# Four chained adapters in one kernel: w1 and the small rows loaded ahead of the bulk, and the lora matrix, wi and wo turned by VectorE in 32x32 blocks instead of by TensorE

## The chip, the cores and the metric

The kernel runs on one core of a Trainium2 chip. Times are microseconds of device time. The core has five engines with queues of their own that meet only at semaphores: TensorE (matmuls and, against an identity matrix, transposes), VectorE, ScalarE, GpSimd and SyncE, which issues most transfers. A timed run executes the whole kernel once; three such runs were made of the kernel before, and one more under the hardware profiler.

## The reference

Two batches of 1024 tokens of width 256 pass through four layers, each added to its input. Each batch picks its own weights by an index.

```
x = x + (x @ W0[subj].T + b0[subj])                                   # L0, 256x256
h = relu(x @ W1[lang] + b1[lang]);  a = x + h @ W2[lang] + b2[lang]   # L1, 256x64, 64x256
x = x + layernorm(x + a) * gamma[lang] + beta[lang]
h = gelu(x @ fc1.T + fc1_b)                                           # L2, 1024 hidden
x = x + concat(h @ fc2.T + fc2_b, h @ experts[exp].T + experts_b[exp])
h = relu(x @ wi.T + 2*(x @ cwi_a.T) @ cwi_b.T + 2*(x @ ewi_a[subj].T) @ ewi_b[subj].T)   # L3
x = x + h @ wo.T + 2*(h @ cwo_a.T) @ cwo_b.T + 2*(h @ ewo_a[subj].T) @ ewo_b[subj].T
```

All is float32. The lora factors have rank 16 (common) and 16 (chosen by the index).

## The kernel before

Tokens are worked in four tiles of 512 (two for each batch), with the features on the partitions. Every float32 product is made of three matmuls in a rounded format: a value is split into a high part (written by ScalarE as a rounding copy) and a low part (value minus high, by VectorE or GpSimd), and high*high + high*low + low*high are summed. So each weight has a `_hi` and a `_lo` tile, and each needs its turn first, since weights arrive with their output rows on the partitions.

The order of all work is one list, `PLAN`, made by `make_plan`; every engine walks it and does its own part of each stage. It begins with a prologue that is written out (tile 0 through L0 and L1), and then has 64 groups g = 0 to 63 for the eight phases of `PHASES`: L2 of tile 0, L2 of 1, L3 of 0, L2 of 2, L3 of 1, L2 of 3, L3 of 2, L3 of 3, eight groups each. Group g has six matmuls `up(g)` into `hid_ps`, the split of the hidden values (ScalarE writes `hid_hi` and `hid`, VectorE `hid_lo(g-1)`), stages put there by `put(g, name, arg)`, and six matmuls `down(g-2)` into `acc`. A phase's end has `res`, in which VectorE adds `acc` to the residual, on which the next phase's first `down` waits half by half.

Names that the change touches:
- w0, w1: the weights of L0 and L1. `w_fold` multiplies w1 by (w0 + 1), so that L1 can start from L0's input; `l1a` uses the result, `l0` uses w0. `w_fold` waits for `w1_raw` (`fold_loaded`). `b_fold` does the same for the bias.
- small rows: b0, b1 (in `b0_raw`), b0 and b2 (in `row_raw`), gamma, beta.
- pieces: raw halves of the big weights that rotate through five slots of `raw`. `w_plain` turns fc1, fc2 and w0 on TensorE into PSUM; `w_turn` does it for wi and wo, and there ScalarE copies the result back into the slot. `w_lora` multiplies the lora factors `la` (the A factors, three copies on 96 partitions) and `lb` (the B factors, turned) on TensorE and VectorE adds the turned raw weight; `w_split` splits the sum.
- `lora_a`: ScalarE rounds `la_raw` to `la`, GpSimd subtracts for its low part, then GpSimd copies `lb_raw` three times into `lb_rep`. `lora_b_wi`, `lora_b_wo`: TensorE turns `lb_rep`, ScalarE and VectorE write `lb` from PSUM.
- batch 0's first rows are issued from ScalarE's queue (`first_loads`) and GpSimd's (`row_loads`); everything else from SyncE's, in the order in which it is written.

Of the kernel before, what the change touches and what calls it, by code (L numbers as in the profile page):

```python
# [30 lines left out]
P = 128  # L31
# [8 lines left out]
RANK2 = 32  # L40
# [4 lines left out]
LAG = 2  # L45


def make_plan():
# [4 lines left out]
            ("w_hi", w0_), ("w_lo", w0_), ("w_plain", fc1_0), ("b0", 0), ("l1a", 0), ("b_fold", 0), ("w_adapt", 0), ("h1", 0),  # L53
# [22 lines left out]
    for at, name in ((1, "l1a"), (1, "h1"), (1, "h1_lo"), (2, "l0"), (2, "x1_copy"), (2, "l1b"), (3, "s"), (4, "stats"),  # L76
                     (5, "centre"), (5, "x2_tok"), (6, "ln_out"), (6, "x2_hi"), (7, "x2_lo"), (7, "x2")):
        put(at, name, 1)
    put(3, "lora_a", 0)
    for at, piece in ((3, "wi_0"), (8, "wi_1"), (12, "wo_0"), (14, "wo_1")):  # L80
        put(at, "w_turn", (0, piece))
    put(8, "lora_b_wi", 0)
    put(9, "lora_b_wo", 0)
    put(7, "w_adapt", 1)
    put(9, "b0", 1)
    put(10, "bias", 1)
    put(10, "w_diag", 1)
    put(11, "w_fold", 1)
    put(11, "w_fold_lo", 1)
    put(12, "b_fold", 1)  # L90
# [17 lines left out]
    for g in range(total + LAG + 2):  # L108
# [16 lines left out]
PAIR_STAGES = ("b0", "bias", "x_in", "w_plain", "w_fold", "b_fold", "l0", "l1a", "l1b", "ln_out", "lora_b_wi", "lora_b_wo",  # L125
               "w_turn", "w_lora", "out")
# [60 lines left out]
def build(nc, x, subj_idx, lang_idx, exp_idx, w0, b0, w1, b1, w2, b2, gamma, beta, fc1_w, fc1_b, fc2_w, fc2_b,  # L187
# [17 lines left out]
    with ExitStack() as ctx:  # L205
# [25 lines left out]
        lb_raw = sb("lb_raw", [P, 2, CHUNKS + K, R])  # L231
        lb_rep = sb("lb_rep", [P, CHUNKS + K, 3, 2, R])
# [68 lines left out]
        lb_copied = sem("lb_copied")  # L301
# [38 lines left out]
        LORA_LOADS = 16  # L340
        X_LOADS = {t: K * P // BLOCK if ("x_in", t) in BY_BLOCKS else 1 for t in range(TILES)}
        OUT_STORES = 16 * K * P // BLOCK

# [66 lines left out]
        def wait_released(pe, stage):  # L410
# [86 lines left out]
        def lora_loads(q, b, own, a_wi, a_wo, b_wi, b_wo):  # L497
# [16 lines left out]
        def _(sp):  # L514
# [12 lines left out]
            def load_piece(n):  # L527
# [10 lines left out]
                elif what in ("fc1", "wi"):  # L538
                    source = (fc1_w if what == "fc1" else wi)[int(half) * HALF:(int(half) + 1) * HALF, :]
# [8 lines left out]
                else:  # L548
                    sp.dma_start(slot.rearrange("p (c f) -> p c f", c=K),
                                 wo[:, int(half) * HALF:(int(half) + 1) * HALF].rearrange(  # L550
                                     "(c p) f -> p c f", p=P)).then_inc(done, 16)

            def load_lora(b):
                if b:
# [3 lines left out]
                    sp.wait_ge(lb_copied, 2 * b)  # L558
# [38 lines left out]
            for stage in PLAN:  # L597
# [665 lines left out]
```

## Time and profile before

| | us |
|---|---|
| median of 3 timed runs | 262.3 (261.46 to 263.69) |
| the profiled execution, time | 263.43 |
| its span (first to last instruction) | 261.7 |
| mean granted clock of TensorE | 0.967 |
| TensorE busy | 239.7 |
| VectorE, ScalarE, GpSimd busy | 130.4, 117.9, 44.4 |

The busy times overlap; only TensorE's is near the span. What matters then is which of TensorE's work can go, where it stands idle, and at which of its two clock levels (1.2 and 2.4 GHz; a granted clock of 0.50 is the lower) it works.

### The profile page before, as it was taken

To read this page: it belongs to the slowest core of one execution; us is meant where nothing else is said; L and a number is where in the kernel's file an instruction comes from. 1 tells how busy PE (TensorE), PEld (TensorE's weight loads), DVE (VectorE), ACT (ScalarE), POOL (GpSimd) and SP (SyncE) were. 2 spreads that over 40 slices of the span, in tenths; PEclk is the share of its full clock that TensorE was granted. 3 is DMA by queue.
4 is the path that set the end of the run, shared out by engine and by line. 5 is a ranking of instruction groups with operands and counts; after the bars stand their busy time and mean duration, and the time that the engine had idled before them with its cause. 6 is when DMAs were issued, how large, how long until landed. Compare 5 with 4: busy or idle time off the path is not lost.

```text
span 261.7 us, 3240 instructions
## 1 busy us (share of the span) xinstructions
PE 239.7 (92%) x1162; PEld 197.9 (76%) x1162; DVE 130.4 (50%) x214; ACT 117.9 (45%) x186; POOL 44.4 (17%) x40
## 2 busy tenths in 40 slices
PE   7089689997979899999999999999989999999994
PEld 7089668886857788888888888888868888888882
DVE  2113837297175267298456352974484454226222
ACT  2116478354935556531564553315735535112111
POOL 3312220081200214601006000010003333000000
PEclk9759979999979999999999999999999999999999
DMA  5749205822410110000005000000022000002202
GB/s 181 228 159 220 50 0 161 159 56 40 100 43 0 34 47 3 0 0 0 3 0 80 1 3 0 0 1 3 0 47 33 3 0 0 0 0 47 36 0 80
DMA packets 30985, 11.89 MB, mean 45 GB/s; under 512 B 23910, under 2 KB 29882, under 8 KB 30970
## 3 DMA queue, kind: packets, MB, share of 16 engines
q1 hardware_dynamic: 29634, 11.02, 18.2%
q10 hardware_dynamic: 1080, 0.66, 0.8%
q8 instruction: 9, 0.15, 0.2%
q14 instruction: 6, 0.05, 0.1%
q0 software_dynamic: 256, 0.01, 0.1%
HBM read 9.59 MB, written 2.10 MB: 45 GB/s over the span
## 4 chain that ended last, share of the span: by engine, by line
PE 75%; ACT 8%; DVE 6%; DMA 3%; POOL 2%; issue 1%; ACTq 1%; SPq 0%; POOLq 0%; DVEq 0%
PE hid_ps L636 11%; PE acc L636 11%; PE hid_ps L637 10%; PE hid_ps L638 10%; PE acc L638 10%; PE acc L637 10%; PE pairs L641 3%; DMA w_raw<-in_L_cond_W_dram 3%; DVE lb L1118 2%; ACT lb L973 2%; DVE x_tok L1104 1%; ACT hid_hi L996 1%; ACT hid L999 1%; POOL la L1187 1%; PE pairs L750 1%
## 5 line engine op out<-in xcount | busy, mean ns | idle before, releaser
L1001 ACT ACTIVATE hid_hi<-hid_ps 128x512 fp32r<-128x512 f32 x32 | 19.1, 597 | 59.3 <-PE hid_ps L638 59.3
L996 ACT ACTIVATE hid_hi<-hid_ps,bias 128x512 fp32r<-128x512 f32 x32 | 22.1, 690 | 39.3 <-PE hid_ps L638 39.0
L1139 DVE SCALAR_TENSOR_TENSOR hid_lo<-hid_ps,hid_hi 128x512 fp32r<-128x512 f32 x32 | 22.0, 686 | 32.5 <-ACT hid_hi L1001 32.5
L1022 DVE TENSOR_TENSOR hid_lo<-hid,hid_hi 128x512 fp32r<-128x512 f32 x32 | 23.4, 733 | 22.4 <-ACT hid L999 22.2
L636 PE MATMUL hid_ps<-res_hi,fc_hi 128*128 128x512 f32 x64 | 26.3, 411 | 1.3 <-DVE res_lo L1111 1.3
L636 PE MATMUL acc<-hid_hi,fc_hi 128*128 128x512 f32 x64 | 26.5, 414 | 1.1 <-DVE res L1156 1.1
L637 PE MATMUL hid_ps<-res_lo,fc_hi 128*128 128x512 f32 x64 | 26.0, 406 | 0.0
L638 PE MATMUL hid_ps<-res_hi,fc_lo 128*128 128x512 f32 x64 | 25.8, 404 | 0.0
L638 PE MATMUL acc<-hid_hi,fc_lo 128*128 128x512 f32 x64 | 25.8, 404 | 0.0
L637 PE MATMUL acc<-hid_lo,fc_hi 128*128 128x512 f32 x64 | 25.8, 403 | 0.0
L636 PE MATMUL acc<-hid_hi,wo_hi 128*128 128x512 f32 x64 | 25.8, 403 | 0.0
L636 PE MATMUL hid_ps<-res_hi,wi_hi 128*128 128x512 f32 x64 | 25.4, 397 | 0.0
L637 PE MATMUL acc<-hid_lo,wo_hi 128*128 128x512 f32 x64 | 25.4, 396 | 0.0
L638 PE MATMUL hid_ps<-res_hi,wi_lo 128*128 128x512 f32 x64 | 25.4, 396 | 0.0
L638 PE MATMUL acc<-hid_hi,wo_lo 128*128 128x512 f32 x64 | 25.4, 396 | 0.0
L637 PE MATMUL hid_ps<-res_lo,wi_hi 128*128 128x512 f32 x64 | 25.3, 396 | 0.0
L999 ACT ACTIVATE hid<-hid_ps,bias 128x512 f32<-128x512 f32 x32 | 21.9, 684 | 0.0
L1187 POOL TENSOR_TENSOR wi_lo<-merged,wi_hi 128x1024 fp32r<-128x1024 f32 x4 | 9.6, 2403 | 55.7 <-ACT wi_hi L985 55.7
L636 PEld LDWEIGHTS hid_ps<-res_hi,fc_hi 128*128 128x128 f32 x64 | 12.4, 194 | 4.4 <-issue 1.5
L1130 DVE TENSOR_TENSOR merged<-pairs,raw 128x1024 f32<-128x1024 f32 x8 | 9.8, 1224 | 11.7 <-PE pairs L732 7.5
L636 PEld LDWEIGHTS acc<-hid_hi,fc_hi 128*128 128x128 f32 x64 | 12.2, 191 | 3.9 <-issue 1.5
L638 PEld LDWEIGHTS hid_ps<-res_hi,fc_lo 128*128 128x128 f32 x64 | 12.5, 196 | 3.1
(151 smaller groups left out, 436.0 us busy)
## 6 DMA issues: line engine op xcount, KB each, us to landing
raw<-in_L_cond_fc_w_dram SPq DMA_DIRECT2D x3, 512.0 KB, 6.3
out_dram<-out_tok SPq DMA_DIRECT2D x24, 64.0 KB, 2.0
raw<-in_L_cond_wi_dram SPq DMA_DIRECT2D x2, 512.0 KB, 5.7
raw<-in_L_cond_wo_dram SPq DMA_DIRECT2D x2, 512.0 KB, 6.7
x_tok<-in_x_dram SPq DMA_DIRECT2D x16, 64.0 KB, 2.4
x_tok<-in_x_dram ACTq DMA_DIRECT2D x1, 512.0 KB, 3.4
raw<-in_L_cond_weight_dram SPq DMA_DIRECT2D x2, 256.0 KB, 3.6
x_tok<-in_x_dram SPq DMA_DIRECT2D x1, 512.0 KB, 7.5
```

Of the source, the lines that this page charges most:

```text
L636: mm(dst, w_hi, a_hi, start=start, stop=False)
L637: mm(dst, w_hi, a_lo, start=False, stop=False)
L638: return mm(dst, w_lo, a_hi, start=False, stop=stop)
L641: return nc.tensor.transpose(dst, source, ident[0:source.shape[0], 0:source.shape[0]])
L973: fn(lb[:, at:at + n * P].rearrange("r (p j) -> r j p", j=n), source[0:3 * RANK2, 0:n * P].rearrange("r (j p) -> r j p", j=n), ACT.Copy, s ...
L996: fn(dst, hid_ps[:, arg % 2], ACT.Gelu, bias=bias_fc1(j)).then_inc(hid_hi_s, 1)
L999: fn(hid[:, n % 2], hid_ps[:, arg % 2], ACT.Gelu, bias=bias_fc1(j)).then_inc(hid_full, 1)
L1001: fn(dst, hid_ps[:, arg % 2], ACT.Relu).then_inc(hid_hi_s, 1)
L1022: return v.tensor_tensor(lo, whole, hi.bitcast(F32), ALU.subtract)
L1130: v.tensor_tensor(merged[:, n % 2], source, raw[:, SLOT[(0, arg[1])]], ALU.add).then_inc(summed, 1)
L1139: v.scalar_tensor_tensor(out=hid_lo[:, s], in0=hid_ps[:, arg % 2], scalar=0.0, in1=hid_hi[:, s].bitcast(F32), op0=ALU.max, op1=ALU.subtrac ...
L1187: return g.tensor_tensor(lo, whole, hi.bitcast(F32), ALU.subtract)
```

## The change

1. Start. ScalarE reads one index instead of two and issues w1's two halves first, then b1 in one transfer. SyncE issues b0 (both places) right after w0, then w2 and b2. It issues fc1_0 only when w1 has landed; gamma, x tile 1, fc2_0, beta, fc1_1 follow. In the prologue fc1_0's turns stand behind `b_fold` instead of ahead of `b0` and `l1a`.
2. wi and wo. They are loaded so that each 32x32 block already stands where it belongs (8 transfers for a half of wi, 16 for a half of wo, in runs of 32 elements), and one VectorE transpose of 128x1024 turns the blocks in place. TensorE and ScalarE have no part in `w_turn` any more.
3. lora. `lb_raw` is loaded three times over in blocks (12 of now 24 transfers, in runs of 16 elements); VectorE turns it (`lora_t`), ScalarE rounds it, VectorE subtracts (`lora_b`). `lora_a`'s low part moves from GpSimd to VectorE. `lb_rep` is gone.
4. Order. Statistics of tile 1 stand a group earlier, batch 1's small stages at groups 5 to 8 instead of 7 to 12, batch 1's lora matrix at 25 to 28 instead of 25, 40, 41; batch 1's small loads go out right behind wi_0 instead of in the walk of the list.

```diff
+WI_WO_AT = (6, "wi_0"), (11, "wi_1"), (12, "wo_0"), (14, "wo_1")
...
-            ("w_hi", w0_), ("w_lo", w0_), ("w_plain", fc1_0), ("b0", 0), ("l1a", 0), ("b_fold", 0), ("w_adapt", 0), ("h1", 0),
+            ("w_hi", w0_), ("w_lo", w0_), ("b0", 0), ("l1a", 0), ("b_fold", 0), ("w_plain", fc1_0), ("w_adapt", 0), ("h1", 0),
...
-    put(8, "lora_b_wi", 0)
-    put(9, "lora_b_wo", 0)
+    for batch, at in ((0, (2, 8, 10)), (1, (25, 27, 28))):
+        for n, name in enumerate(("lora_a", "lora_t", "lora_b")):
+            put(at[n], name, batch)
+    for at, name in ((5, "b0"), (5, "bias"), (6, "w_diag"), (7, "w_adapt"), (7, "w_fold"), (8, "w_fold_lo"), (8, "b_fold")):
+        put(at, name, 1)
...
-            q.dma_start(lb_raw[:, own, 0:CHUNKS, :], b_wi.rearrange("(p j) r -> p j r", j=CHUNKS)).then_inc(lora_loaded[b], 16)
-            q.dma_start(lb_raw[:, own, CHUNKS:CHUNKS + K, :], b_wo.rearrange("(p j) r -> p j r", j=K)).then_inc(lora_loaded[b], 16)
+                blocks = lb_raw[rep * RANK2:(rep + 1) * RANK2].rearrange("p (n r) -> p n r", r=RANK2)[:, :, own * R:(own + 1) * R]
+                q.dma_start(blocks[:, 0:F // RANK2], b_wi.rearrange("(n p) r -> p n r", p=RANK2)).then_inc(lora_loaded[b], 16)
+                q.dma_start(blocks[:, F // RANK2:], b_wo.rearrange("(n p) r -> p n r", p=RANK2)).then_inc(lora_loaded[b], 16)
...
+                    source = source.rearrange("(b r) (k a c) -> k a r b c", r=BLOCK, k=across, c=BLOCK)
+                    parts = slot.rearrange("p (k b c) -> p k b c", k=across, c=BLOCK)
+                    for k in range(across):
+                        for a in range(P // BLOCK):
+                            sp.dma_start(parts[a * BLOCK:(a + 1) * BLOCK, k], source[k, a]).then_inc(done, 16)
...
+            sp.wait_ge(fold_loaded[0], 16 * 2)
+            load_piece(PIECE_NO[(0, "fc1_0")])
...
+                elif name == "lora_a":
+                    dve.wait_ge(la_hi, arg + 1)
+                    low = slice(2 * RANK2, 3 * RANK2)
+                    subtract_high(la[low], la_raw[low], la[low]).then_inc(la_lo, 1)
+                elif name == "lora_t":
+                    dve.wait_ge(lora_loaded[arg], 16 * LORA_LOADS)
+                    v.transpose(lb_raw[:], lb_raw[:]).then_inc(lb_turned, 1)
+                elif name == "lora_b":
+                    dve.wait_ge(lb_hi, arg + 1)
+                    low = slice(RANK2, 2 * RANK2)
+                    v.scalar_tensor_tensor(out=lb[low], in0=lb_raw[low], scalar=ALPHA, in1=lb[low].bitcast(F32),
+                                           op0=ALU.mult, op1=ALU.subtract).then_inc(lb_lo, 1)
+                elif name == "w_turn":
+                    dve.wait_ge(raw_loaded[SLOT[arg]], 16 * loads_by(arg))
+                    v.transpose(raw[:, SLOT[arg]], raw[:, SLOT[arg]]).then_inc(turned, 1)
```

The first place is the start. ScalarE's queue before, from its first instruction (w_raw is w1, b_raw holds b0 and b1, TENSOR_LOAD reads an index):

```order
L853 DMA x_tok<-in_x_dram 128x4x256
L855 ACT_TABLE_LOAD
L855 ACTIVATE table_warm<-mhalf 128x1
L858 TENSOR_LOAD idx
L858 ISA x2
L858 TENSOR_LOAD idx
L858 ISA x2
L454 ISA
L454 DMA b_raw<-in_L_cond_bias_dram 2x128
L456 ISA
L456 DMA b_raw<-in_L_cond_b_dram 1x64 x2
```

and after:

```order
L845 DMA x_tok<-in_x_dram 128x4x256
L847 ACT_TABLE_LOAD
L847 ACTIVATE table_warm<-mhalf 128x1
L849 TENSOR_LOAD idx
L849 ISA x2
L451 ISA
L451 DMA w_raw<-in_L_cond_W_dram 128x2x64 x2
L453 ISA
L453 DMA b_raw<-in_L_cond_b_dram 1x2x64
```

One index read and the b0 and b1 issues no longer stand ahead of w1. SyncE's queue at the same place, after (w_raw here is w2, raw<-fc_w is fc1_0, raw<-weight is w0):

```order
L529 DMA raw<-in_L_cond_weight_dram 128x2x256
L445 ISA
L445 DMA b_raw<-in_L_cond_bias_dram 2x128
L446 DMA row_raw<-in_L_cond_bias_dram 2x256
L574 TENSOR_LOAD idx
L574 ISA x2
L486 ISA
L486 DMA w_raw<-in_L_cond_W_dram 64x256 x2
L488 DMA w_bias_raw<-in_L_cond_W_dram 64x256
L458 ISA
L458 DMA row_raw<-in_L_cond_b_dram 2x256
L533 DMA raw<-in_L_cond_fc_w_dram 128x4x256
```

fc1_0 stood right behind w0 before; now five transfers and an index read are ahead of it, and its wait on w1.

The second place is VectorE at group 25, where batch 1's fc2_1 is split and phase 2's residual is added (fc_lo is fc2_1's low part, res the residual, 2 halves). Before:

```order
L1022 TENSOR_TENSOR hid_lo<-hid,hid_hi 128x512
L1022 TENSOR_TENSOR fc_lo<-pairs,fc_hi 128x8x128
L1156 TENSOR_TENSOR res<-acc,res 128x512 x2
L1022 TENSOR_TENSOR hid_lo<-hid,hid_hi 128x512
L1041 STREAM_TRANSPOSE out_tok<-res 128x512 x2
```

and after:

```order
L1008 TENSOR_TENSOR hid_lo<-hid,hid_hi 128x512
L1008 TENSOR_TENSOR la<-la_raw,la 32x1280
L1008 TENSOR_TENSOR fc_lo<-pairs,fc_hi 128x8x128
L1150 TENSOR_TENSOR res<-acc,res 128x512 x2
L1008 TENSOR_TENSOR hid_lo<-hid,hid_hi 128x512
L1027 STREAM_TRANSPOSE out_tok<-res 128x512 x2
L1008 TENSOR_TENSOR hid_lo<-hid,hid_hi 128x512
L1106 STREAM_TRANSPOSE lb_raw<-lb_raw 96x1280
```

la's subtraction stands now between hid_lo(24) and fc2_1's low part, and lb's transpose two groups behind.

The third place is VectorE from group 9 to group 11 after (res and res_lo are the first phase's residual, merged is wi_0's sum):

```order
L1147 SCALAR_TENSOR_TENSOR res<-acc,bias,res 128x512 x2
L1008 TENSOR_TENSOR hid_lo<-hid,hid_hi 128x512
L1008 TENSOR_TENSOR res_lo<-res,res_hi 128x1024
L1110 SCALAR_TENSOR_TENSOR lb<-lb_raw,lb 32x1280
L1008 TENSOR_TENSOR hid_lo<-hid,hid_hi 128x512
L1114 STREAM_TRANSPOSE raw<-raw 128x1024
L1124 TENSOR_TENSOR merged<-pairs,raw 128x1024
```

Before, lb's two subtractions stood ahead of `res`, and no transpose of raw was in this queue.

## Rows read from the trace of the kernel before

**Rows 1.** The page, busy time of each engine.
```profile
PE 239.7 (92%) x1162; PEld 197.9 (76%) x1162; DVE 130.4 (50%) x214; ACT 117.9 (45%) x186; POOL 44.4 (17%) x40
```
**Rows 2.** Waits of TensorE: line, releaser, us in total, times, longest.
```profile
PE hid_ps L683 <- DMA w_raw<-in_L_cond_W_dram: 7.3, 1, 7.3
PE pairs L641 <- DVE x_tok L1104: 3.7, 2, 2.2
PE pairs L641 <- DVE lb L1118: 1.8, 1, 1.8
...
PE acc L636 <- DVE res L1156: 1.1, 1, 1.1
PE pairs L641 <- ACT raw L891: 1.1, 1, 1.1
```
**Rows 3.** The chain that ended last, first 41 us: start, us, what.
```profile
3.73 0.47 ACTq L858
...
7.25 6.61 DMA w_raw<-in_L_cond_W_dram
...
13.91 2.08 PE hid_ps L683 x8
...
25.43 1.28 DVE x_tok L1076 x2
...
34.22 0.77 PE hid_ps L636
```
**Rows 4.** Stretches: busy us of each engine, granted clock, transfer share, GB/s.
```profile
10.00:20.00 10.00, 6.09 (x24) 5.55 (x25) 1.11 (x2) 1.16 (x3) 0.72 (x1) 0.50 0.65 207
...
59.00:62.00 3.00, 1.48 (x12) 1.05 (x10) 3.00 (x6) 1.37 (x3) 0.88 (x1) 1.00 0.00 0
...
74.00:78.00 4.00, 3.61 (x9) 2.89 (x10) 2.75 (x5) 0.17 (x1) 0.00 (x0) 0.58 0.08 21
```
**Rows 5.** Transfers: w_raw's from issue to landing, then two groups of the page.
```profile
DMA to landing us min/median/max: 2.0/2.1/6.6
...
raw<-in_L_cond_fc_w_dram SPq DMA_DIRECT2D x3, 512.0 KB, 6.3
...
x_tok<-in_x_dram ACTq DMA_DIRECT2D x1, 512.0 KB, 3.4
```
**Rows 6.** The chain at wo_1's eight turns in group 14.
```profile
95.49 0.87 PE pairs L641 x8
```
**Rows 7.** GpSimd at 56 us.
```profile
55.97 1.73 POOL L1206 COPY lb_rep<-lb_raw 128x480 f32<-128x480 f32 x2
```
**Rows 8.** Group 25 in order of time: VectorE, ScalarE, TensorE's first down(24).
```profile
133.76 1.23 DVE L1022 TENSOR_TENSOR fc_lo<-pairs,fc_hi 128x1024 fp32r<-128x1024 f32 x1 [0.23 <-ACT fc_hi L914]
135.92 1.40 DVE L1156 TENSOR_TENSOR res<-acc,res 128x512 f32<-128x512 f32 x2 [0.93 <-PE acc L638]
...
136.37 1.26 ACT L970 ACTIVATE la<-la_raw 96x1280 fp32r<-96x1280 f32 x1
...
137.83 0.39 PE L636 MATMUL acc<-hid_hi,fc_hi 128*128 128x512 f32 x1
```
**Rows 9.** Groups 10 and 11: ScalarE's last hid of group 10, TensorE's w_fold.
```profile
79.78 0.68 ACT L999 ACTIVATE hid<-hid_ps,bias 128x512 f32<-128x512 f32 x1
...
82.15 1.05 PE L683 MATMUL pairs<-w_raw,raw 128*128 128x128 f32 x8
```
**Rows 10.** VectorE's block transposes of x tile 2, and its load from 41 to 87.
```profile
95.07 1.30 DVE L1034 STREAM_TRANSPOSE x_tok<-x_tok 128x512 f32<-128x512 f32 x2
...
41.00:87.00 46.00, 42.71 (x217) 35.15 (x216) 26.65 (x43) 26.37 (x43) 8.15 (x7) 0.96 0.35 80
```
**Rows 11.** SyncE's issues of one lora row and of seven x blocks; a stretch of output blocks.
```profile
19.78 0.42 SPq L502 DMA_DIRECT2D la_raw<-_L_cond_common_wo_a_dram  x1
...
41.88 8.95 SPq L525 DMA_DIRECT2D x_tok<-in_x_dram  x7
...
141.00:143.00 2.00, 2.00 (x11) 1.59 (x10) 0.97 (x2) 1.11 (x2) 1.25 (x2) 1.00 0.75 118
```

More of the change, by code:

```diff
@@ L75, in make_plan @@
             put(at, name, piece)
-    for at, name in ((1, "l1a"), (1, "h1"), (1, "h1_lo"), (2, "l0"), (2, "x1_copy"), (2, "l1b"), (3, "s"), (4, "stats"),
-                     (5, "centre"), (5, "x2_tok"), (6, "ln_out"), (6, "x2_hi"), (7, "x2_lo"), (7, "x2")):
+    for at, name in ((1, "l1a"), (1, "h1"), (1, "h1_lo"), (2, "l0"), (2, "x1_copy"), (2, "l1b"), (2, "s"), (3, "stats"),
+                     (4, "centre"), (5, "x2_tok"), (6, "ln_out"), (6, "x2_hi"), (7, "x2_lo"), (7, "x2")):
         put(at, name, 1)
-    put(3, "lora_a", 0)
-    for at, piece in ((3, "wi_0"), (8, "wi_1"), (12, "wo_0"), (14, "wo_1")):
+    for at, piece in WI_WO_AT:
         put(at, "w_turn", (0, piece))
-    put(8, "lora_b_wi", 0)
-    put(9, "lora_b_wo", 0)
[L84 to L90, printed above, removed]
+    for batch, at in ((0, (2, 8, 10)), (1, (25, 27, 28))):
[3 more added lines that the diff above has]
+        put(at, name, 1)
     for at, piece in ((11, "wi_0"), (13, "wo_0"), (15, "wi_1"), (16, "wo_1")):
@@ L123 @@
 PLAN = make_plan()
-PAIR_STAGES = ("b0", "bias", "x_in", "w_plain", "w_fold", "b_fold", "l0", "l1a", "l1b", "ln_out", "lora_b_wi", "lora_b_wo",
-               "w_turn", "w_lora", "out")
+PAIR_STAGES = ("b0", "bias", "x_in", "w_plain", "w_fold", "b_fold", "l0", "l1a", "l1b", "ln_out",
+               "w_lora", "out")
 BY_BLOCKS = {("x_in", 2), ("x_in", 3), ("out", 0), ("out", 1), ("out", 2)}
@@ L339, in build, with loads_by @@
         layer2_before = {ph: ph - n for ph, n in layer3_before.items()}
-        LORA_LOADS = 16
+        LORA_LOADS = 24
         X_LOADS = {t: K * P // BLOCK if ("x_in", t) in BY_BLOCKS else 1 for t in range(TILES)}
         OUT_STORES = 16 * K * P // BLOCK
+        def loads_by(piece):
+            count = {"fc2_1": 2, "wi_0": 8, "wi_1": 8, "wo_0": 16, "wo_1": 16}
+            return sum(count.get(a[1], 1) for a in PIECES[:PIECE_NO[piece] + 1] if SLOT[a] == SLOT[piece])
         def out_before(t):
@@ L570, in _ @@
             load_piece(PIECE_NO[(0, "w0")])
-            load_piece(PIECE_NO[(0, "fc1_0")])
+            sp.wait_ge(rows_zero, 1)
+            b0_loads(sp, subj[0], 0)
             sp.wait_ge(lang_loaded, 16)
@@ L696, in _ @@
                         pe.wait_ge(diag_added, b + 1)
-                    loads = sum(2 if a[1] == "fc2_1" else 1 for a in PIECES[:n + 1] if SLOT[a] == SLOT[arg])
-                    pe.wait_ge(raw_loaded[SLOT[arg]], 16 * loads)
+                    pe.wait_ge(raw_loaded[SLOT[arg]], 16 * loads_by(arg))
                     view = shaped(dst, piece)
@@ L712, in _ @@
                     last.then_inc(pair_full, 1)
-                elif name in ("lora_b_wi", "lora_b_wo"):
-                    pe.wait_ge(lb_copied, 2 * (arg + 1))
-                    first, n = (0, CHUNKS) if name == "lora_b_wi" else (CHUNKS, K)
-                    for j in range(n):
-                        last = turn(dst[0:3 * RANK2, j * P:(j + 1) * P],
-                                    lb_rep[:, first + j].rearrange("p a b r -> p (a b r)"))
-                    last.then_inc(pair_full, 1)
                 elif name == "w_lora":
@@ L889, in _ @@
                         fn(res_hi[:, s, k], source, ACT.Copy).then_inc(x_hi, 1)
-                elif name == "w_turn":
-                    fn(raw[:, SLOT[arg]], source, ACT.Copy).then_inc(turned, 1)
                 elif name == "w_fold":
```

121 lines of the change are left out of this document (40 added, 81 removed).

## The prediction

> **What bounds the kernel now.** I read the page first, then who TensorE waits for, then the chain that ended last, then the clock by stretches. TensorE is busy for 92% of the span [rows 1], so two things can move the time: work taken off TensorE, and its gaps. The gaps are few and have names [rows 2]: 7.3 us for w1 at the start, two waits of 2.2 and 1.5 us for VectorE's x_tok (the first in the prologue, the second at group 6), 1.8 for the lora matrix lb, 1.1 for a raw weight that ScalarE copies back, 1.1 for a residual sum behind the second lb. The chain [rows 3] shows what the first is: ScalarE reads two indices from 3.73, issues b0 and b1, and its second w1 transfer goes out at 7.25 and takes 6.61 us to 13.87. Everything to the first up group (34.22) hangs on that. The clock by stretches [rows 4] shows what gaps cost beside themselves: half clock (0.50) from 10 to 20 us after the first gap, and 0.58 of full over 74 to 78 after the wait for lb, but full clock around the gap of 1.5 us between 59 and 62.
>
> The profiled execution took 263.43 us around a span of 261.7; the median of the timed runs is 262.3. I sum changes and take them off the median.
>
> **Term 1, the start.** ScalarE now reads one index and issues w1 first. It starts its index reads at 3.73 and the first of them with its register moves takes 0.7 us [rows 3]; so the two w1 issues leave at about 4.6 and 5.1 instead of 6.75 and 7.25. The eight transfers into tiles of this name landed in 2.0 to 6.6 us, median 2.1 [rows 5]. With fc1_0 held back until w1 has landed, little is in flight beside it (x tile 0, w0, two small rows, w2), so I take the median: w1 is there at 7.3 to 7.5, and w_fold begins 6.4 us earlier than 13.91. The bound on the other side is 6.6 us to landing, 11.7.
>
> TensorE then is idle for about 1 us instead of 7.3 after the turns of x. Before, it worked at half clock from 13.9 to 20 [rows 4]. The gap of 1.5 us at 59.7 left the clock alone [rows 4], so I take it at full through the prologue. Worked out at full clock: w_fold 0.9 (half of 2.08 in [rows 3], less pipelining), w0's turns 0.4, a pause of 0.5 until w1 low is written (ScalarE 0.4 and VectorE 0.4 after w_fold, now with nothing but four turns under them), l1a 1.4, b_fold 0.3: TensorE asks for fc1_0 at 11.1. That transfer leaves only at 7.7. The same size took 3.4 us alone and a median of 6.3 in traffic [rows 5]; it is first in its queue, so 4.7, landing at 12.4 (bounds 11.1 and 14.0). Turns 0.9 [rows 6], l0 2.9 (24 matmuls of 256 columns, 0.12 apart) and half of l1b 0.5 bring the first sum s to 16.8, where it stood at 25.43 [rows 3]. From there to the first up group the same VectorE chain runs (8.8 us), so the group starts at 25.6: **8.6 us earlier** (6.3 if the clock is half again, 9.9 if fc1_0 lands at once).
>
> **Term 2, work off TensorE.** Gone are 32 transposes of wi and wo and 20 of lora blocks. Eight take 0.87 us on the chain [rows 6], so 52 take **5.65 us**. They stood in stretches where TensorE is never idle, thus count in full.
>
> **Term 3, gaps that go.** The lb wait of 1.8 [rows 2] came from ScalarE's and VectorE's strided writes of lb behind TensorE's turns; its half clock afterwards cost 4 us x (1 - 0.58) = 1.7 [rows 4]. The 1.5 at group 6: GpSimd copied lb_rep from 55.97 [rows 7] while rstd queued behind; that copy is gone and statistics stand one group earlier. The two of 1.1: no raw is copied by ScalarE now, and the second lb is made in groups 27 and 28, far ahead of the residual. Together 5.4 + 1.7 = **7.1 us**.
>
> **Term 4, new waits.** The low part of la moves from GpSimd to VectorE, whose queue is in order. In group 25 it stands ahead of fc2_1's low part and of the residual res(2). VectorE reaches it early, where fc2_1's low part starts at 133.76 before, and stands still until ScalarE's la copy, 136.37 plus 1.26 = 137.63 [rows 8]. Then la's own subtraction (32x1280; fc2_1's, 1024 wide, takes 1.23, so 1.5), fc2_1's 1.23, the first of the two halves of res 0.7: 141.1. TensorE's down(24) went at 137.83 [rows 8] and needs that half. **New wait 3.2 us**, and by the 1.8 us gap at 72.6 that was followed by half clock, **1.7 us** more for the clock. In group 10 lb's low part waits for a ScalarE copy that stands behind res_hi and two hid writes: their end at 80.46, the copy 1.26 (as la), VectorE 1.5, so 83.2, and TensorE asks for lb at 82.15 where w_fold stood [rows 9]; w_fold has moved away. That is 1.05; with TensorE not slowed by the clock just before, it comes up to 0.7 earlier, so 1.0 to 1.8, taken as **1.5 us**, without a clock fall.
>
> **Term 5, what is hidden.** Four transposes of 128x1024 in VectorE: two of 512 take 1.30 [rows 10], so 5.2 us in groups 6, 11, 12 and 14, and two of lb 1.6 each. VectorE is busy for 27 of the 46 us between 41 and 87 [rows 10], and hid_lo has two groups (5.6 us) of slack; in no group but 10 and 25 do its waits add up to more. Costed at nothing; without the slack each would cost its 1.3.
> SP now issues 24 lora transfers (16 before), of which 12 in runs of 64 bytes, 8 for wi_0, 12 small ones, then 8 + 16 + 16 for the rest. At 0.42 us each [rows 11], and 1 us for those of 1024 runs, the lora takes 13.5 us from about 13, wi_0 4, the small ones 7.5: the last small row, for bias(1), lands near 40.5. TensorE asks for it in group 5, at about 47. Under it lie 6.8 us, over them the price of rival D. wi_0 must be turned near 50, is landed near 33.
> Runs of 128 bytes (the output blocks from 141 to 143) moved at 118 GB/s with the transfer engines busy for 0.75 [rows 11], 157 if they had been busy throughout. A piece of 512 KB is then 3.3 to 4.3 us. The Trainium skill ("DMA: Bandwidth & Descriptors", Specifications) puts full rate at 512 bytes and more, which speaks against block loads; the trace agrees by those 118 GB/s.
>
> **Sum.** -8.6 - 5.65 - 7.1 + 3.2 + 1.7 + 1.5 = -14.95 us; 262.3 - 15.0 = **247.3 us**.
>
> **Rivals.**
> A. The clock falls in the prologue all the same (TensorE has small pauses at 6.6, 9 and 11). Term 1 is 6.3 instead of 8.6: 249.6. For it: it fell near 10 before; against it: after 7.3 us of nothing.
> B. The new waits of term 4 cost less: VectorE's queue has room, or la's copy comes earlier. With both waits gone and no clock fall the sum is -21.35: 241; with only the first gone 242.5, with only the second gone 245.9. Against it: the order of the rows in VectorE's queue leaves no way around, once ScalarE is where it was.
> C. w1 lands late anyway. Its runs are 256 bytes and it shares the engines with x and w0. At 6.6 us to landing it is there at 11.7, and fc1_0, which now waits for it, lands at 16.4, when TensorE has all else done. Of term 1 then some 1.5 us remain: 254.4. The first of the two w1 transfers landed in about 2 us in denser traffic, which speaks against it.
> D. **Slower than before:** the SP queue. Eight x block loads (512 runs each) needed 8.95 us for seven while wo was ahead of them [rows 11], 1.3 each instead of 0.42. If the lora's six issues of 1024 runs go at twice that and the rest in proportion, SP is 9.5 us late, TensorE waits 2.7 for bias(1): 250. Batch 1's rows would have to be 6.8 + 15 = 22 us late for a loss, which means some 4.5 us for each transfer of 1024 runs of 64 bytes. Decisive point: 6.8 us of lateness for any wait, 22 for a slower kernel; then 263 to 270.
> E. The change doesn't do what it says, because what w1's wait gives back is lost to fc1_0's, which is issued 4.2 us later than before. That is C seen from the other transfer, and its chance is held there.
>
> **How the numbers follow.** Forecast (term 4 as worked out, full clock) 0.55; A 0.15; B 0.12; C 0.09; D with a small wait 0.06, with a loss 0.03. Within 1% is about what a measurement of this kernel can tell from no change. Faster by over 1% are all but D's loss and a mixture of C and D: 0.94; within 1%, 0.03; slower 0.03. The range takes in most of B from below (242) and C from above (254.5); left out are B's end, half of D and C's tail, together under 2 in 10.
>
> **What would show it.** w_raw's second transfer landed by 7.5 and w_fold at 7.5 (term 1); clock 1.00 over 10 to 20; TensorE waiting for fc1_0 about 1 us; first up group near 25.6. No turns of raw wi, wo or lb on TensorE. No gap at group 6 and none at group 41. A wait of some 3 us of TensorE on res with VectorE's la ahead of it, near 123 us, and one of 1.5 on lb near 67. If the first is missing, term 4 is wrong and B holds; if TensorE waits for b_raw or bias_raw near 47, D does.

## The result, and the profile after

| | before | after |
|---|---|---|
| median, us | 262.18 (261.46 to 263.69) | 249.31 (245.45 to 250.87) |
| profiled execution, us | 263.43 | 250.29 |
| its span, us | 261.7 | 248.6 |
| granted clock in it | 0.967 | 0.982 |

By the medians of all executions the changed kernel is 12.9 us faster; 247.3 was predicted, with a range of 242 to 254.5. Its four executions took 250.29 us at a granted clock of 0.982, 250.87 at 0.972, 248.32 at 0.993 and 245.45 at 1.000. Ratios leave out slow executions, those over 1.5% above the fastest of their kernel, so that here the mean of 248.32 and 245.45 stands against that of before: 0.941 (95% interval 0.929 to 0.953), where the medians give 0.951. The profile that is read below is of the execution with 250.29.

I read the views in the order of the prediction. First the page, busy time of each engine, which answers [rows 1]:

```profile
PE 232.3 (93%) x1110; PEld 191.3 (77%) x1110; DVE 134.5 (54%) x220; ACT 111.6 (45%) x180; POOL 34.0 (14%) x30
```

52 TensorE instructions fewer, and 7.4 us less busy time; VectorE has 4 us more, GpSimd 10 less. TensorE is still what the span consists of, so the next view is whom it waits for (line, releaser, us in total, times, longest), which answers [rows 2]:

```profile
PE acc L641 <- DVE res L1150: 3.2, 1, 3.2
...
PE pairs L646 <- DMA bias_raw<-in_L_cond_experts_b_dram: 1.8, 1, 1.8
PE pairs L719 <- DVE lb L1110: 1.7, 1, 1.7
...
PE pairs L646 <- DVE x_tok L1090: 0.8, 1, 0.8
PE hid_ps L688 <- DMA w_raw<-in_L_cond_W_dram: 0.8, 1, 0.8
PE hid_ps L646 <- DMA raw<-in_L_cond_fc_w_dram: 0.8, 1, 0.8
```

The wait for w1 is 0.8 instead of 7.3. Of x_tok's two waits one is left, in the prologue. The wait for a copied raw is gone. So are the waits of 1.1 for a residual at 190 us and of 1.8 for lb that ended at 74.39; the 3.2 for a residual (res, group 25) and the 1.7 for lb (ended at 69.60) stand in other places and are new, and so is the one for bias_raw.

**The start.** TensorE's instructions that waited, in order of time (start, us, what, idle before and releaser):

```profile
7.48 2.07 PE L688 MATMUL hid_ps<-w_raw,raw 128*128 128x128 f32 x8 [0.76 <-DMA w_raw<-in_L_cond_W_dram]
...
12.87 1.07 PE L646 MATMUL pairs<-ident,raw 128*128 128x128 f32 x8 [0.18 <-DMA raw<-in_L_cond_fc_w_dram]
...
19.68 1.06 PE L646 MATMUL hid_ps<-ident,raw 128*128 128x128 f32 x8 [0.76 <-DMA raw<-in_L_cond_fc_w_dram]
...
23.75 1.09 PE L646 MATMUL pairs<-ident,x_tok 128*128 128x128 f32 x8 [0.78 <-DVE x_tok L1090]
...
26.12 0.47 PE L641 MATMUL hid_ps<-res_hi,fc_hi 128*128 128x512 f32 x1 [1.28 <-DVE res_lo L1097]
```

w_fold at 7.48 (13.91 in [rows 3]), the first up group at 26.12 instead of 34.22: 8.1 us. The clock over the stretches where it was low before [rows 4], and where it is low now (busy us of TensorE, granted clock, transfer share, GB/s):

```profile
10.00:20.00 10.00, 9.06 (x65) 1.00 0.93 244
...
124.00:126.00 2.00, 1.60 (x4) 0.50 0.03 8
126.00:130.00 4.00, 4.00 (x11) 0.50 0.55 86
130.00:134.00 4.00, 4.00 (x18) 0.96 0.29 45
```

Full clock in the prologue. Behind the gap that ends at 124.39 it is half until about 130, which costs 1.60 x 0.5 + 4.00 x 0.5 + 4.00 x 0.04 = 3.0 us.

**Group 25.** VectorE in order of time, then ScalarE, then TensorE, which answers [rows 8]:

```profile
120.91 1.48 DVE L1008 TENSOR_TENSOR la<-la_raw,la 32x1280 fp32r<-32x1280 f32 x1 [4.13 <-ACT la L958]
122.43 1.23 DVE L1008 TENSOR_TENSOR fc_lo<-pairs,fc_hi 128x1024 fp32r<-128x1024 f32 x1
123.57 1.28 DVE L1150 TENSOR_TENSOR res<-acc,res 128x512 f32<-128x512 f32 x2
...
119.61 1.26 ACT L958 ACTIVATE la<-la_raw 96x1280 fp32r<-96x1280 f32 x1
...
124.39 0.77 PE L641 MATMUL acc<-hid_hi,fc_hi 128*128 128x512 f32 x1 [3.17 <-DVE res L1150]
```

VectorE stands still for 4.13 us until ScalarE has copied la, with fc2_1's low part and the residual behind it; only then can down(24) go. In group 10 the same happens with lb:

```profile
66.68 1.26 ACT L961 ACTIVATE lb<-lb_raw 96x1280 fp32r<-96x1280 f32 x1
...
67.97 1.48 DVE L1110 SCALAR_TENSOR_TENSOR lb<-lb_raw,lb 32x1280 fp32r<-32x1280 f32 x1 [1.08 <-ACT lb L961]
...
69.60 0.70 PE L719 MATMUL pairs<-lb,la 96*128 96x512 f32 x2 [1.66 <-DVE lb L1110]
```

**SyncE's queue**, which [rows 11] were to price (start, us, line, transfer):

```profile
8.80 0.42 SPq L533 DMA_DIRECT2D raw<-in_L_cond_fc_w_dram  x1
...
16.15 0.58 SPq L494 DMA_DIRECT2D la_raw<-_L_cond_common_wi_a_dram  x1
...
19.98 0.42 SPq L497 DMA_DIRECT2D lb_raw<-_L_cond_common_wi_b_dram  x1
20.44 3.91 SPq L498 DMA_DIRECT2D lb_raw<-_L_cond_common_wo_b_dram  x1
24.39 1.50 SPq L494 DMA_DIRECT2D la_raw<-_L_cond_common_wi_a_dram  x1
...
34.08 5.19 SPq L550 DMA_DIRECT2D raw<-in_L_cond_wi_dram  x8
...
47.01 0.23 SPq L480 DMA_DIRECT2D bias_raw<-in_L_cond_experts_b_dram  x1
```

and what TensorE had from the last of them:

```profile
48.50 0.19 PE L646 MATMUL pairs<-ident,bias_raw 3*128 3x3 f32 x1 [1.75 <-DMA bias_raw<-in_L_cond_experts_b_dram]
```

The 24 lora issues took 17.9 us (16.15 to 34.03) and wi_0's eight 5.2; the last small row left at 47.01, when TensorE had already wanted it since 46.75.

**The account.** The span is 13.1 us shorter. 8.1 of it lie ahead of the first up group. Behind it, 5.65 for the 52 turns; 5.5 for the gaps of before (1.8, 1.5, 1.1, 1.1); 1.5 for the half clock behind the old wait for lb (3.61 us of work in that stretch of [rows 4], times 0.42), and 1.5 for another stretch of before, which the prediction didn't count:

```profile
34.00:38.00 4.00, 3.79 (x15) 0.61 0.00 0
```

(TensorE in the kernel before, right behind its waits in the prologue: 3.79 x 0.39 = 1.5.) Against these 14.15 stand 3.2 + 1.7 + 1.75 of waits and 3.0 of half clock, 9.65 in all. That makes 4.5 behind the first group, where 5.0 are measured; 0.5 has no name.

### The profile page after: what moved, and what is told of

It reads as the page before. It is cut to its first block, busy times and chain, and to the rows that moved or that the text cites. A ratio compares the mean times of both kernels' runs of the same rounds, so it can differ in the third digit from the quotient of the medians.

```text
span 248.6 us, 3162 instructions
## 1 busy us (share of the span) xinstructions
PE 232.3 (93%) x1110; PEld 191.3 (77%) x1110; DVE 134.5 (54%) x220; ACT 111.6 (45%) x180; POOL 34.0 (14%) x30
## 3 DMA queue, kind: packets, MB, share of 16 engines
q1 hardware_dynamic: 59790, 11.69, 26.1%
## 4 chain that ended last, share of the span: by engine, by line
PE 73%; SPq 16%; issue 3%; DVE 3%; ACT 2%; DMA 1%; DVEq 0%; ACTq 0%
PE acc L641 11%; PE acc L642 11%; PE acc L643 11%; PE hid_ps L643 11%; PE hid_ps L641 11%; PE hid_ps L642 10%; SPq L498 3%; SPq L550 2%; PE pairs L646 2%; SPq L494 2%; SPq L486 1%; SPq L497 1%; SPq L495 1%; PE pairs L719 1%; PE pairs L742 1%
## 5 line engine op out<-in xcount | busy, mean ns | idle before, releaser
L1008 DVE TENSOR_TENSOR hid_lo<-hid,hid_hi 128x512 fp32r<-128x512 f32 x32 | 22.2, 696 | 20.6 <-ACT hid L985 20.5
L641 PE MATMUL acc<-hid_hi,wo_hi 128*128 128x512 f32 x64 | 25.6, 400 | 0.0
L1183 POOL TENSOR_TENSOR rstd<-var_eps,mhalf 128x4 f32<-128x4 f32 x4 | 4.6, 1138 | 87.0 <-DVE var_eps L1076 87.0
L643 PEld LDWEIGHTS acc<-hid_hi,fc_lo 128*128 128x128 f32 x64 | 12.4, 195 | 3.1
```

Source lines behind the costliest of these rows:

```text
L641: mm(dst, w_hi, a_hi, start=start, stop=False)
L643: return mm(dst, w_lo, a_hi, start=False, stop=stop)
L1008: return v.tensor_tensor(lo, whole, hi.bitcast(F32), ALU.subtract)
```

## The experiments

Every kernel is the changed one with one edit unless said otherwise; the kernel before ran beside each group of four kernels (medians 261.54, 262.12 and 262.31), and ratios, formed as in the result, are against it.

| kernel | median us (range) | ratio, 95% interval |
|---|---|---|
| start_alone | 253.64 (252.6 to 255.71) | 0.968 (0.964 to 0.972) |
| rest_alone | 256.67 (256.52 to 257.67) | 0.982 (0.979 to 0.985) |
| fc1_behind_w0 | 248.56 (247.64 to 249.18) | 0.949 (0.945 to 0.952) |
| turns_on_tensor | 248.2 (248.11 to 252.23) | 0.948 (0.946 to 0.951) |
| after_again | 247.73 (247.04 to 248.63) | 0.943 (0.939 to 0.948) |
| la_late | 243.57 (242.12 to 245.55) | 0.927 (0.922 to 0.931) |
| small_first | 247.61 (245.55 to 248.16) | 0.942 (0.936 to 0.949) |
| lora_early | 246.74 (245.08 to 247.82) | 0.939 (0.933 to 0.945) |
| all_three | 240.36 (240.28 to 244.56) | 0.917 (0.912 to 0.922) |
| two_lora | 241.58 (240.29 to 242.1) | 0.921 (0.916 to 0.925) |
| all_tensor_turns | 243.75 (243.63 to 247.7) | 0.930 (0.925 to 0.935) |
| all_fc1_mid | 243.67 (243.23 to 244.13) | 0.930 (0.926 to 0.934) |

### The two halves: start_alone and rest_alone

start_alone is the kernel before with the new start (index read, order of issues, fc1_0 behind w1); rest_alone is the changed kernel with the old start. The core of the edit that separates them:

```diff
-            act.wait_ge(subj_loaded, 16)
             act.wait_ge(lang_loaded, 16)
-            subj, lang = (act.value_load(idx[0:1, n * B:n * B + 1], min_val=0, max_val=table.shape[0] - 1)
-                          for n, table in ((0, w0), (1, w1)))
-            first_loads(act, subj, lang, 0)
+            lang = act.value_load(idx[0:1, B:B + 1], min_val=0, max_val=w1.shape[0] - 1)
+            b1_w1_loads(act, lang, 0)
```

> The kernel before with the new start alone (w1 first on ScalarE's queue, b0 and b2 on SyncE's, fc1_0 after w1, its turns behind b_fold); wi, wo and lora as before. My theory: the start is worth what the first up group moved in the changed kernel, 34.22 to 26.12, so 8.1 us: 254. w_fold at 7.5, granted clock 1.00 from 10 to 20. Rival 1: the gain needs the rest of the change too (later work waits for loads that SyncE issues no earlier than before), and the first up group moves but the end moves by 4 us or less. Rival 2: the gain is mostly the wait for w1 and not the clock; then it would show with half clock in the prologue and about 6 us.

> The changed kernel with the start of before (same queues and order for batch 0's small rows, w1 and fc1_0; b0, b1 and b2 in the new combined transfers). My theory: minus 5.65 for turns, minus 7.1 for gaps, plus 3.2 and 1.7 at group 25, plus 1.65 for lb, and no wait for bias_raw since the groups come 8 us later under the same queue: 256. Rival: the SyncE queue slips as much as the groups, the wait for bias_raw stays, 257.7. If terms 2 and 3 were sized wrongly the sum of this and of the start alone misses the changed kernel's 12.9 us by more than 2.

Measured against the kernel before of the same group: -7.9 us for the start (254 expected, 253.64 measured) and -4.9 for the rest (256 expected, 256.67 measured). Together they give -12.8; the whole change gave -12.9, and -14.4 when it was run again (after_again, below), so the halves add up within 2 us and no closer. The traces show that they are not quite independent: rest_alone has no wait for bias_raw, as was expected of it, and start_alone's clock is at 0.57 from 26 to 30 us, where the changed kernel's is full. start_alone's first group stands where the changed kernel's does:

```profile
7.27 1.16 PE L691 MATMUL hid_ps<-w_raw,raw 128*128 128x128 f32 x8 [1.03 <-DMA w_raw<-in_L_cond_W_dram]
...
25.97 0.67 PE L644 MATMUL hid_ps<-res_hi,fc_hi 128*128 128x512 f32 x1 [1.28 <-DVE res_lo L1117]
```

### Is it w1's place, or the quiet around it? fc1_behind_w0 and all_fc1_mid

```diff
             load_piece(PIECE_NO[(0, "w0")])
+            load_piece(PIECE_NO[(0, "fc1_0")])
             sp.wait_ge(rows_zero, 1)
...
-            sp.wait_ge(fold_loaded[0], 16 * 2)
-            load_piece(PIECE_NO[(0, "fc1_0")])
```

> The changed kernel, but fc1_0 is issued right behind w0, as before, with no wait for w1. Theory (traffic): w1 landed late before because bulk stood in SyncE's ring of the same transfer engines; with 512 KB in flight from 3.6 its second half lands again after 3 us or more, w_fold starts at 8.5 to 11.7 and the kernel is 1 to 4 us slower than the changed one: 250.5 to 253. Rival (place in ScalarE's queue): only the issue time of w1 mattered; it lands by 7.5 all the same, fc1_0 is there early, and the time is that of the changed kernel or 0.2 us less.

Within the noise of the changed kernel (248.56 against 249.31 and 247.73), as the rival said and not the traffic theory with its 250.5 to 253. But the rival's landing of w1 by 7.5 missed too: in this profile w1's wait is 1.9 us, and w_fold starts at 8.36. The clock fell behind that wait (busy us of TensorE, its weight loads, VectorE, ScalarE, GpSimd; granted clock, transfer share, GB/s),

```profile
9.00:12.00 3.00, 3.00 (x14) 2.32 (x13) 1.12 (x2) 1.04 (x3) 0.73 (x1) 0.58 0.33 84
```

but TensorE has no wait for fc1_0, fc2_0 or bias_raw (SyncE issues that row at 44.13 instead of 47.01), and the first group starts at 26.68. So of the 8.1 us by which the changed start brings the first group forward, 7.5 are there without the hold, by the new order of the queues alone; in this kernel holding fc1_0 back buys 0.9 us for w1 and pays it elsewhere.

all_fc1_mid is the best kernel (all_three, below) with fc1_0 issued behind the b0 rows, at 4.77 instead of 8.8.

> As all_three, but fc1_0 is issued by SyncE behind the b0 rows, ahead of w2 (near 5.5 instead of 8.8), without waiting for w1. Theory 1: the prologue is bound by when SyncE gets to fc1_0; it lands near 10.5 instead of 12.6, w1 is some 0.5 later by the traffic, and the first up group comes 1 us earlier: 1 us faster than all_three. Theory 2: fc1_0 takes from w1 what it wins, as in fc1_behind_w0, where w1 waited 1.9 and the clock fell: the same or up to 1 us slower. Theory 3: w2, now 0.7 later, is what l1b or w_adapt waits for: 0.5 slower.

Theory 2, and stronger than it said: 3.3 us slower than all_three. TensorE's first wait and its first up group:

```profile
9.35 1.19 PE L687 MATMUL hid_ps<-w_raw,raw 128*128 128x128 f32 x8 [2.63 <-DMA w_raw<-in_L_cond_W_dram]
...
27.66 0.77 PE L640 MATMUL hid_ps<-res_hi,fc_hi 128*128 128x512 f32 x1 [1.28 <-DVE res_lo L1096]
```

Its transfers of w1 and w2, from issue to landing:

```profile
DMA to landing us min/median/max: 2.9/3.2/4.5
```

and its stretches (busy us of TensorE, granted clock, transfer share, GB/s):

```profile
9.00:12.00 3.00, 2.65 (x14) 0.73 0.43 96
12.00:16.00 4.00, 4.00 (x24) 0.78 0.99 337
...
26.00:34.00 8.00, 6.63 (x32) 0.79 0.60 84
```

The first two of these views of all_three:

```profile
7.32 1.16 PE L688 MATMUL hid_ps<-w_raw,raw 128*128 128x128 f32 x8 [0.59 <-DMA w_raw<-in_L_cond_W_dram]
...
26.02 0.47 PE L641 MATMUL hid_ps<-res_hi,fc_hi 128*128 128x512 f32 x1 [1.28 <-DVE res_lo L1097]
```

```profile
DMA to landing us min/median/max: 2.1/2.1/2.3
```

With 512 KB of fc1_0 beside them the 64 KB pieces take up to 4.5 us instead of 2.3, the gap is 2.6 instead of 0.6, and behind it the clock falls. 1.6 us are lost by the first group (27.66 against 26.02), and 6.63 x 0.21 = 1.4 by the low clock behind it. In the changed kernel itself the hold is never felt as a wait: SyncE gets to fc1_0 at 8.80, when w1 has landed.

### What the turns cost TensorE: turns_on_tensor and all_tensor_turns

wi and wo are loaded in whole rows (1 transfer for each half instead of 8 or 16), turned by TensorE into PSUM, copied back by ScalarE; lora stays with VectorE. The loads (wo's), the turn that VectorE loses and the copy that ScalarE gets:

```diff
-                        for a in range(P // BLOCK):
-                            sp.dma_start(parts[a * BLOCK:(a + 1) * BLOCK, k], source[k, a]).then_inc(done, 16)
+                    sp.dma_start(slot.rearrange("p (c f) -> p c f", c=K),
+                                 wo[:, int(half) * HALF:(int(half) + 1) * HALF].rearrange(
+                                     "(c p) f -> p c f", p=P)).then_inc(done, 16)
...
-                    v.transpose(raw[:, SLOT[arg]], raw[:, SLOT[arg]]).then_inc(turned, 1)
...
+                elif name == "w_turn":
+                    fn(raw[:, SLOT[arg]], source, ACT.Copy).then_inc(turned, 1)
```

> The changed kernel, but wi and wo are loaded in whole rows again and turned by TensorE, with ScalarE's copy back; lora stays with VectorE. Theory: 32 turns cost 3.5 us on TensorE, and SyncE has 44 transfers fewer, so the wait of 1.75 us for bias_raw goes: 251 against 249.3. Rival: VectorE's four transposes delay others by as much as TensorE saves, then the time is that of the changed kernel less 1.75, 247.5; or ScalarE's copies bring back a wait of about 1 us for a raw weight, 252.

251 was expected and missed. The median, 248.2, cannot be told from the changed kernel's 249.31 and 247.73, which looks as if block loads and VectorE transposes brought nothing. The profile says otherwise: no wait for bias_raw (SyncE issues that row at 41.77, since wi_0 is one transfer), 0.8 for lb instead of 1.7, and full clock behind the gap of 3.2, where the changed kernel's profile lost 3.0. These three hide the cost; the first two come with the edit, while for the third no run shows more than that it differs between executions. all_tensor_turns is the same edit in the kernel that has none of these gaps:

> As all_three, but wi and wo are loaded in whole rows, turned by TensorE and copied back by ScalarE, as in the kernel before: 32 transposes more on TensorE, 0.11 us each. Theory (term 2): 3.5 us slower than all_three, since no other wait differs; turns_on_tensor gave only some 1 to 2.7 because it lost the wait for bias_raw and half of that for lb on the way. Rival 1: ScalarE's copies of raw bring a wait as they did before (1.1 us), then 4.6. Rival 2: the transposes hide in gaps, under 2.

243.75 against 240.36, 3.4 us, and as much between the executions at a clock of 1.000 (243.69 and 243.81; 240.30 and 240.42). 32 turns by [rows 6] are 3.5. No new wait is in its profile. Term 2's price is confirmed for these 32; for the 20 of the lora it was not run by itself.

### The three waits: la_late, lora_early, small_first

after_again is the changed kernel once more, beside them.

> The changed kernel once more, on the chip of the three kernels that follow, so that they have something to be held against. Every theory expects its time again, 249, and in its profile the wait of 3.2 us for res near 121, of 1.7 for lb near 68 and of 1.8 for bias_raw near 47. Whether the clock falls behind the wait for res is open: it did in the changed kernel's profile, and didn't in that of the kernel whose wi and wo TensorE turns.

It had the three waits again (3.2, 1.7, 1.4). The clock behind the first fell less:

```profile
122.00:126.00 4.00, 2.09 (x6) 1.70 (x7) 4.00 (x6) 0.04 (x1) 0.00 (x0) 0.79 0.02 4
126.00:130.00 4.00, 4.00 (x16) 3.17 (x15) 2.35 (x4) 1.27 (x2) 0.00 (x0) 0.79 0.67 106
```

**la_late:**

```diff
-    for batch, at in ((0, (2, 8, 10)), (1, (25, 27, 28))):
+    for batch, at in ((0, (2, 8, 10)), (1, (27, 28, 29))):
```

> Batch 1's lora arrays in groups 27, 28 and 29 instead of 25, 27 and 28: VectorE's subtraction for la no longer stands ahead of fc2_1's low part and of the residual. Theory (term 4): the wait of 3.2 us for res near 121 goes, and with it the half clock behind it where there was any (1.5 to 3): 244.5 to 246. Rival 1: ScalarE's and VectorE's work on la only moves two groups on and holds fc1 or l1b of batch 1 there, so that a wait of 2 to 3 us takes its place: 248 to 249. Rival 2: the residual is late for another reason (its queue in VectorE is long in any case, as in the kernel before, where it was 1.1 late): 1 us of it stays, 247.

243.57, 4.2 us less than after_again and 0.9 below the theory's range: the 3.2 and about 1 of clock. No rival wait came. VectorE now adds the residual when it is due, and la's subtraction later, where nothing hangs on it:

```profile
118.31 1.23 DVE L1008 TENSOR_TENSOR fc_lo<-pairs,fc_hi 128x1024 fp32r<-128x1024 f32 x1 [0.22 <-ACT fc_hi L902]
120.47 1.39 DVE L1150 TENSOR_TENSOR res<-acc,res 128x512 f32<-128x512 f32 x2 [0.94 <-PE acc L643]
...
127.85 1.48 DVE L1008 TENSOR_TENSOR la<-la_raw,la 32x1280 fp32r<-32x1280 f32 x1 [3.27 <-ACT la L958]
```

Its profile also shows that a shorter gap can cost clock: behind the wait for bias_raw of 1.7 us,

```profile
49.00:54.00 5.00, 5.00 (x21) 0.66 0.67 106
```

5 x 0.34 = 1.7 us, which no other profile of these kernels has at this place.

**lora_early:**

```diff
-    for batch, at in ((0, (2, 8, 10)), ...
+    for batch, at in ((0, (2, 7, 8)), ...
```

> Batch 0's lora_t and lora_b in groups 7 and 8 instead of 8 and 10: ScalarE's copy and VectorE's subtraction of lb run some 6 us earlier. Theory (term 4): the wait of 1.7 us for lb near 68 goes: 247.4. Rival 1: VectorE is loaded in groups 6 to 8 with a transpose and batch 1's statistics, so that x_tok or a hid_lo is late by 1 to 2 us instead: 249. Rival 2: lb_raw has not landed by group 8 (SyncE issued the last of it at 34), which would need a landing after 55: 250.

246.74, 1.0 less than after_again; the wait for lb is gone from the profile and none came in its place. The theory's place is right; of its 1.7 us the medians show 1.0, with intervals too wide to tell these apart.

**small_first:** the four small rows' issues of batch 1 move from behind wi_0 to ahead of `load_lora(0)`.

```diff
             load_piece(PIECE_NO[(0, "fc2_1")])
+            gamma_loads(sp, lang[1], 1)
+            beta_loads(sp, lang[1], 1)
+            shared_bias_loads(sp, rest_loaded[1], bias_raw[1], 0)
+            expert_bias_load(sp, expert[1], 1)
             load_lora(0)
```

> Batch 1's gamma, beta, shared bias and expert bias are issued before the lora matrices instead of behind wi_0. Theory: SyncE's queue is late because of the lora's transfers and a few full queues, so the wait of 1.8 us for bias_raw near 47 goes and nothing else moves: 247.3. Rival: the four rows stand 2 us ahead of the lora, which then lands 2 us later, and lb waits longer near 68, 1 to 2 us: 248.5 to 249.

The wait is gone and the profiled span is 1.6 us shorter (245.4 and 247.0, both at a clock of 0.993), but the medians agree (247.61, 247.73): inconclusive, as the clock behind the 3.2 us gap differs from execution to execution by more than the effect. So the three were put together, and one of them taken out again.

> All three edits of the changed kernel at once: batch 1's lora two groups later, batch 0's lora one and two groups earlier, batch 1's small rows ahead of the lora loads. Theory: the three waits (3.2, 1.7 and 1.6 us in the profiles) are gone and independent of each other, and with the gaps goes the half clock behind them: 247.7 - 4.2 - 1.0 to 1.7 - 0.1 to 1.7, 240 to 242.5, with a clock near 1.00 in nearly every execution. Rival: VectorE is too full to take the edits together, a new wait of 1 to 2 us shows, 243 to 244.

> As all_three, but the small rows of batch 1 stay behind wi_0: the wait for bias_raw is the only difference. It alone was not resolved by small_first, whose profile was 1.6 us shorter but whose median was the same, since its other gaps let the clock fall differently from execution to execution. Theory: with those gaps gone the wait shows at its size, and this kernel is 1.4 to 1.8 us slower than all_three. Rival: SyncE's lateness costs nothing in most executions, both take the same time within 0.5.

all_three takes 240.36, ratio 0.917, within the 240 to 242.5 of its theory: 21.9 us less than the kernel before it ran beside, and 7.4 less than after_again. Three of its four executions lie between 240.28 and 240.42, at a clock of 0.996 to 1.000; the fourth, not profiled, took 244.56 at 0.977. The page of the first has TensorE busy for 95% of the span:

```profile
PE 227.5 (95%) x1110; PEld 187.8 (79%) x1110; DVE 134.4 (56%) x220; ACT 111.8 (47%) x180; POOL 34.1 (14%) x30
```

and from 30 us to the tail no gap is over 0.5 us. A stretch that had two of the three (busy us of TensorE, its weight loads, VectorE, ScalarE, GpSimd; granted clock, transfer share, GB/s):

```profile
62.00:125.00 63.00, 63.00 (x301) 51.83 (x300) 43.19 (x67) 32.61 (x49) 10.72 (x5) 1.00 0.34 55
```

two_lora, with the small rows back behind wi_0, has 241.58 and this one wait more:

```profile
PE pairs L646 <- DMA bias_raw<-in_L_cond_experts_b_dram: 1.1, 1, 1.1
```

1.2 us by the medians, 1.1 by the wait; its fastest execution is as fast as all_three's (240.29). That SyncE lost less time in that one is likely but not shown, as it was not profiled. The intervals of the two ratios overlap (0.912 to 0.922, 0.916 to 0.925): the price rests on wait and median agreeing.

## Why the prediction held, and where it did not

**Term 1** (-8.6, measured -8.1). w1 landed as said (w_fold 7.48, said 7.5), the prologue kept full clock, and the first group came at 26.1 instead of 25.6. The mechanism was mis-told in one point: fc1_0 is not held back by w1 but by SyncE's own queue, which got to it at 8.80, not 7.7. Its landing was 12.9, inside the bounds of 11.1 and 14.0. TensorE waited for it 0.2 us, not about 1, as it asked later than I had worked out (1.2 in after_again). What came beside it was unforeseen: fc2_0, behind it in the same queue, is waited for 0.8 us. start_alone gives the half by itself, 7.9. Rivals A, C and E did not happen; fc1_behind_w0 and all_fc1_mid show the condition of A and C, w1 late by 1 and 2 us and the clock falling behind it, and how near it is.

**Term 2** (-5.65). 52 instructions are gone; the 32 of wi and wo are worth 3.4 us measured, 3.5 worked out. The Trainium skill ("VectorE: DVE Perf Modes", Rules for kernel authors) calls VectorE's transpose the fastest for 32x32 blocks. Here the 128x1024 turn takes 1.24 us on VectorE and eight TensorE transposes 0.87 [rows 6]: what wins is not the shorter one, but the one on the engine with room. No run here times TensorE on 32x32 blocks, so the page's comparison itself is not tested.

**Term 3** (-7.1). All four gaps went. Of clock there was 1.5 us more to win than I counted: before, it was at 0.61 from 34 to 38, behind the waits in the prologue. The view from which [rows 4] are taken had it, with 0.58 from 33 to 37, and I left it out of the sum. The half clock at 74 I had priced by the length of the stretch, 1.7; by the work in it it is 1.5. With the gaps added up to 5.5, term 3 should have been 8.5.

**Term 4** (+6.4, measured 7.9 in the profiled execution). Both waits came at their places, 3.2 as said and 1.7 where 1.5 was said, so rival B did not happen; la_late and lora_early remove each alone, by moving the lora stages that hold the subtractions which the prediction named. Low by 1.3 was the clock behind the first, 3.0 in this execution instead of 1.7. It is 1.3 in after_again (2.09 and 4.00 us of work at 0.79) and nothing in turns_on_tensor: a term with a spread, not a number.

**Term 5** (0, measured +1.8). This step failed. VectorE's transposes cost nothing, as said; SyncE's queue did. I said that the last small row lands at 40.5 with 6.8 us to spare, and it was issued at 47.01. The lora took 17.9 us instead of 13.5, and it started at 16.15, not 13. I had priced the transfers of 1024 runs at 1 us each, for which no row spoke, and they take 0.42 or less, but for a few: what takes time are those at which SyncE stands still (3.91, 1.50, 1.15), and the longest of them has 256 runs, not 1024. The prediction's own sign of rival D, TensorE waiting for bias_raw near 47, is there. D had its wait at 2.7 and its chance at 0.06; the lateness was there, though not where D put it, in every transfer of many runs. It deserved more: [rows 11] already had seven issues in 8.95 us. Its other half, a kernel slower than before, was far off.

The sum was -14.95, the span of the profiled executions shows -13.1. The misses between them add up to 2.3: +0.5 in term 1, -1.4 in term 3, +1.5 in term 4, +1.8 in term 5. That is 0.5 more than the 1.85 to be explained, and is the part of the account without a name. That terms 3 and 5 missed in opposite directions is luck: without term 3's missed gain the sum would have been off by over 3 us. The median, 249.31, lies nearer to the 249.6 of A and the 250 of D than to 247.3; by the traces it is the forecast's mechanism with D's wait and more half clock behind group 25.

The Trainium skill's rule in term 5 ("DMA: Bandwidth & Descriptors", Specifications: full rate from 512 bytes on) agrees in direction with these runs; none tests the 512 bytes themselves. Between 47 and 66 us, with wi_1 and wo in runs of 128 bytes under way, the changed kernel moves 81 GB/s with the transfer engines busy for 0.51 of the time, 159 if they were busy throughout. turns_on_tensor, which loads wi_1 and wo in whole rows between 40 and 50, moves 205 at 0.79 there, 260 on the same footing, though x blocks in short runs are among it; the prologue's large loads in whole rows had 337 at 0.99 (all_fc1_mid, above). The lower rate cost nothing, as TensorE never waits for wi or wo.

## What to carry to other kernels

When an operation moves into an engine with an in-order queue, look at what it must wait for there and who stands behind it: 3.2 us here came from a subtraction of 1.5 us, and VectorE's wait for its input, that nobody needed for some groups, and shifting it by two groups gave all of it back. The same holds of a queue of issues: a small row that is wanted at a fixed time goes ahead of bulk loads, since the time they take to issue isn't the sum of their parts. And price an edit in a kernel without other gaps: next to three gaps, the turns on TensorE could not be told from the changed kernel, and without them they cost 3.4 us.

## What the runs showed of the hardware

- Most issues by SyncE take 0.2 to 0.6 us, even for 1024 runs of 64 bytes (0.42), but among the lora's single ones took 1.15, 1.50 and 3.91 us, with many small transfers under way; the 24 lora issues took 17.9 us, where 24 x 0.42 would give 10.
- Behind a TensorE gap of 3.2 us at the same place the granted clock was 0.50 over 126 to 130 (changed kernel), 0.63 (fc1_behind_w0), 0.79 (after_again), and 1.00 (turns_on_tensor). Behind 1.7 us for lb it was 1.00 in the changed kernel, after_again, la_late and small_first, but 0.58 behind 1.8 us before [rows 4]; behind 1.7 us for bias_raw 0.66 in one (la_late) and 1.00 behind 1.1 to 1.9 us in the others; behind w1's wait in the prologue 0.73 from 9 to 12 after 2.6 us (all_fc1_mid), 0.58 after 1.9 (fc1_behind_w0), and 1.00 after 0.4 to 1.5. A gap's cost is its length plus 0 to 3 us of half clock, and executions of one kernel differ by that.
- VectorE turns the blocks of 128x1024 fp32 in 1.24 us and of 96x1280 in 1.50, the same as its elementwise operations of these widths (1.23 and 1.48).
